# Reordering the facts store, the gathers, the second half of the shared expert and the sum of the choices in a mixture-of-experts block

**Profile.** The page is one execution under the profiler, slowest core; times in us unless marked ns, Lnnn a source line. Parts: engine busy times, 40 slices in busy tenths (PEclk is TensorE's granted clock), DMA queues, the critical chain, the costliest instruction groups (busy, mean ns, idle before and its releaser), DMA issues. The chain is left out here.

```text
span 584.8 us, 10669 instructions
## 1 busy us (share of the span) xinstructions
PE 433.1 (74%) x3248; PEld 248.9 (43%) x3248; DVE 313.5 (54%) x1323; ACT 224.3 (38%) x607; POOL 131.3 (22%) x243
## 2 busy tenths in 40 slices
PE   2964887966807959999999999966953887976800
PEld 2722433522304536666666666644711532622300
DVE  5352213333449965888888888857441213232448
ACT  1320011111204556988888888855320011111200
POOL 1002112233454420111111111000002112233455
PEclk9986888987957975999999999999685878887955
DMA  8999999997472069980020000000893366697275
GB/s 253 333 363 388 329 352 356 354 346 271 146 319 121 0 240 357 361 284 1 0 72 2 0 0 1 0 2 0 291 362 102 135 207 199 241 370 262 74 296 216
DMA packets 39178, 117.05 MB, mean 200 GB/s; under 512 B 4482, under 2 KB 24036, under 8 KB 34532
## 3 DMA queue, kind: packets, MB, share of 16 engines
q1 hardware_dynamic: 33476, 105.02, 51.0%
q0 software_dynamic: 3584, 10.51, 5.4%
q10 hardware_dynamic: 2080, 1.06, 0.7%
HBM read 95.58 MB, written 20.98 MB: 199 GB/s over the span
## 5 line engine op out<-in xcount | busy, mean ns | idle before, releaser
L1178 PE MATMUL bank<-ident,at_probs 128*128 128x128 f32 x384 | 65.8, 292 | 7.1 <-ACT at_probsT L1032 4.2
L492 POOL DMA_INDIRECT choice_table<-ff_y,ff_scatter_index x32 | 32.4, 1012 | 155.1 <-ACT ff_y L557 155.1
L1043 ACT ACTIVATE at_probs<-scratch,at_neg_max 128x256 f32<-128x256 f32 x128 | 63.3, 494 | 0.0
L676 DVE TENSOR_TENSOR ff_h<-bank,ff_gsilu 128x176 f32<-128x176 f32 x32 | 10.9, 341 | 97.3 <-ACT ff_gsilu L550 97.3
L1167 PE MATMUL bank<-at_qkT 32*128 32x256 f32 (+1 forms) x512 | 61.3, 365 | 2.0 <-DVE at_neg_max L1108 2.0
L550 ACT ACTIVATE ff_gsilu<-bank 128x176 f32<-128x176 f32 x32 | 10.1, 317 | 134.3 <-PE bank L817 134.3
L1108 DVE CUSTOM_DVE_ANT_0 scratch<-bank,at_bias,at_neg_offset 128x256 f32<-128x256 f32 x128 | 61.4, 480 | 0.1
L1041 ACT ACTIVATE at_probs<-scratch,at_neg_max 128x128 f32<-128x128 f32 x128 | 50.4, 394 | 27.6 <-DVE at_neg_max L1108 24.8
L1178 PEld LDWEIGHTS bank<-ident,at_probs 128*128 128x128 f32 x384 | 41.4, 144 | 38.7 <-DVE at_probsT L1076 14.3
L1106 DVE CUSTOM_DVE_ANT_0 scratch<-bank,at_bias,at_neg_offset 128x128 f32<-128x128 f32 x128 | 44.7, 349 | 24.4 <-issue 19.2
L480 POOL DMA_INDIRECT ff_xg<-token_rows,ff_gather_index x32 | 33.1, 1034 | 104.3 <-DMA token_rows<-ff_facts 95.1
(11 more groups left out here) (164 smaller groups left out, 784.8 us busy)
## 6 DMA issues: line engine op xcount, KB each, us to landing
w_wide<-in_w_gu SPq DMA_DIRECT2D x16, 1408.0 KB, 11.3
choice_table<-zeros SPq DMA_DIRECT2D x16, 768.0 KB, 10.1
scratch<-in_w_gu SPq DMA_DIRECT2D x8, 1408.0 KB, 11.4
ff_w_wide<-in_w_gu SPq DMA_DIRECT2D x8, 1408.0 KB, 15.9
w_wide<-in_w_lo SPq DMA_DIRECT2D x16, 512.0 KB, 11.9
scratch<-choice_table SPq DMA_DIRECT2D x8, 768.0 KB, 6.5
ff_w_wide<-choice_table SPq DMA_DIRECT2D x8, 768.0 KB, 11.8
scratch<-in_w_lo SPq DMA_DIRECT2D x8, 512.0 KB, 12.3
```

Of the source, the lines that this page charges most:

```text
L492: pool.indirect_dma_start(out=w.table, out_offset=bass.IndirectOffsetOnAxis(ap=scatter_index[:, n:n + 1], axis=0), in_=y[:, n % YBUFS, :], ...
L1043: act.activation(probs[:, k, P:P + S], neg_scores[:, k % 4, P:P + S], ACT.Exp, bias=neg_max[:, k, 1:2], scale=-1.0).then_inc(exp_done, 1)
L1178: ins = pe.transpose(probs_banks[a][:, j * P:j * P + P], probs[:, (2 * p + a) % 8, j * P:j * P + P], m.ident[:, :])
```

**Old kernel.**

| what | value |
|---|---|
| time, median of 3 runs (lowest to highest) | 585.57 us (585.29 to 586.35) |
| the profiled execution: its own time, and its span | 586.56 us, 584.8 us |
| PE busy | 433.1 us (74%) |
| DVE busy | 313.5 us (54%) |
| ACT busy | 224.3 us (38%) |
| POOL busy | 131.3 us (22%) |
| granted TensorE clock, mean over the span | 0.855 |
| DMA traffic | 117.05 MB, mean 200 GB/s |
| facts stores, from issue to landing | 9.8 us in the first feed-forward, 17.3 us in the second |

**Reference program.**

```python
def moe(x, gate_w, w_gate, w_up, w_down):      # x: [1024, 256], E = 64, K = 6, I = 176, CAP = 32
    scores = softmax(x @ gate_w.T)
    topk_w, topk_i = top_k(scores, K)
    # each expert takes its first CAP tokens, in token order; later ones are dropped
    buf = zeros((E, CAP + 1, H)).at[flat_i, slot].set(x[token_ids])
    g = einsum('ech,ehi->eci', buf, w_gate)
    u = einsum('ech,ehi->eci', buf, w_up)
    y = einsum('eci,eih->ech', silu(g) * u, w_down)
    return (y[flat_i, slot] * (flat_w * valid)[:, None]).reshape(T, K, H).sum(axis=1)

def ffn(x, ...):
    return moe(x, ...) + (silu(x @ sw_gate) * (x @ sw_up)) @ sw_down   # shared expert, inner width 352

x = x + 0.5 * ffn(layernorm(x))
x = x + attention(layernorm(x))
x = x + 0.5 * ffn(layernorm(x))
```

**Modification.** The store of the facts moves from ScalarE's DMA queue to SyncE's program, where it stands behind the stores of `xn` and the loads of a few chunks (chunks 0 to 2 in the first feed-forward, chunks 4 and 5 in the second) and ahead of the zeroing of the table and of the other loads of the ring. GpSimd issues gather n + 4 before scatter n - 1, where it used to issue it after scatter n. The three `shared_up` parts of the second half of the shared expert go from rounds 1, 2 and 3 to rounds 5, 7 and 9 of TensorE's program, and its `shared_down` from round 4 to round 11, with the parts of ScalarE and VectorE to match. The sum of the six choices and the residual is done by VectorE alone (four instructions a tile: one of 768 columns, three of 256), where GpSimd did two of the additions. Two renamings of semaphores are left out of the diff.

```diff
@@ -416,14 +416,17 @@
                 load(1)
             for t in range(NT):
                 store_xn(t)
+            early_loads = range(2, 3) if first else range(KEPT, KEPT + 2)
+            for n in early_loads:
+                load(n)
+            sp.wait_ge(rsum_ready, 1)
+            sp.wait_ge(rank_ready, 1)
+            sp.wait_ge(expl_ready, NT)
+            sp.dma_start(row_tiles[:, :, DM:ROW], facts[:, :, :]).then_inc(facts_stored, 16)
             if first:
-                load(2)
                 zero_table(sp, w, m, range(NT), table_zeroed)
-                for n in range(3, RING):
-                    load(n)
-            else:
-                for n in range(KEPT, RING):
-                    load(n)
+            for n in range(early_loads.stop, RING):
+                load(n)
             for n in range(RING, NC):
                 sp.wait_ge(y_psum, n + 1 - RING)
                 load(n)
@@ -482,9 +485,7 @@
                     in_offset=bass.IndirectOffsetOnAxis(ap=gather_index[:, n:n + 1], axis=0),
                     bounds_check=T, oob_is_err=False).then_inc(gathered[n % AHEAD], 16)
 
-            for n in range(AHEAD):
-                gather(n)
-            for n in range(NC):
+            def scatter(n):
                 pool.wait_ge(y_ready, n + 1)
                 pool.wait_ge(scatter_ready, n + 1)
                 if n == 0:
@@ -493,17 +494,15 @@
                     out=w.table, out_offset=bass.IndirectOffsetOnAxis(ap=scatter_index[:, n:n + 1], axis=0),
                     in_=y[:, n % YBUFS, :], in_offset=None,
                     bounds_check=T * TOPK - 1, oob_is_err=False).then_inc(scattered[n % YBUFS], 16)
+
+            for n in range(AHEAD):
+                gather(n)
+            for n in range(NC):
                 if n + AHEAD < NC:
                     gather(n + AHEAD)
-
-
-            pool.wait_ge(sh_added, 4)
-            for t in range(NT):
-                pool.wait_ge(choices_loaded[t], 16)
-                fifth, sixth = (choice_rows[t][:, k * DM:(k + 1) * DM] for k in (4, 5))
-                pool.tensor_tensor(fifth, fifth, sixth, ALU.add).then_inc(last_pair_ready, 1)
-                pool.wait_ge(last_pair_ready, t + 1)
-                pool.tensor_tensor(fifth, fifth, m.x[:, t, :], ALU.add).then_inc(last_x_ready, 1)
+                if n > 0:
+                    scatter(n - 1)
+            scatter(NC - 1)
             if first:
                 pool.wait_ge(x_ready, NT)
                 pool.memset(padded_qk(m), 0.0).then_inc(pad_ready, 1)
@@ -527,10 +526,6 @@
             act.activation(left_out[:, :], rank_bank[:, :], ACT.Relu, bias=1.0, scale=-1.0).then_inc(left_out_ready, 1)
             act.wait_ge(rank_psum, 1)
             act.copy(facts[:, :, E:2 * E], rank_bank[:, :].rearrange("p (t e) -> p t e", e=E)).then_inc(rank_ready, 1)
-            act.wait_ge(rsum_ready, 1)
-            act.wait_ge(rank_ready, 1)
-            act.wait_ge(expl_ready, NT)
-            act.dma_start(row_tiles[:, :, DM:ROW], facts[:, :, :]).then_inc(facts_stored, 16)
 
             def shared_silu(k):
                 act.wait_ge(sh_up_psum, k + 1)
@@ -561,8 +556,8 @@
                 gate(n)
                 if n > 0:
                     weigh(n - 1)
-                if 1 <= n <= 3:
-                    shared_silu(2 + n)
+                if n in (6, 8, 10):
+                    shared_silu(n // 2)
             weigh(NC - 1)
             if first:
                 project_tiles_scalar(act, m, after, qkv_psum, qkv_copied)
@@ -697,11 +692,11 @@
                 take_hidden(n)
                 if n + 1 < NC:
                     slot_facts(n + 1)
-                if n == 1:
+                if n == 0:
                     shared_add(0)
-                if 2 <= n <= 4:
-                    shared_hidden(1 + n)
-                if n == 6:
+                if n in (6, 8, 10):
+                    shared_hidden(n // 2)
+                if n == 12:
                     shared_add(1)
 
 
@@ -709,13 +704,14 @@
             for t in range(NT):
                 vec.wait_ge(choices_loaded[t], 16)
                 rows = choice_rows[t]
-                vec.tensor_tensor(rows[:, 0:2 * DM], rows[:, 0:2 * DM], rows[:, 2 * DM:4 * DM], ALU.add)\
+                vec.tensor_tensor(rows[:, 0:3 * DM], rows[:, 0:3 * DM], rows[:, 3 * DM:6 * DM], ALU.add)\
                    .then_inc(threes_ready, 1)
                 vec.wait_ge(threes_ready, t + 1)
+                vec.tensor_tensor(m.x[:, t, :], m.x[:, t, :], rows[:, 2 * DM:3 * DM], ALU.add).then_inc(third_ready, 1)
                 vec.tensor_tensor(rows[:, 0:DM], rows[:, 0:DM], rows[:, DM:2 * DM], ALU.add).then_inc(total_ready, 1)
+                vec.wait_ge(third_ready, t + 1)
                 vec.wait_ge(total_ready, t + 1)
-                vec.wait_ge(last_x_ready, t + 1)
-                vec.tensor_tensor(m.x[:, t, :], rows[:, 0:DM], rows[:, 4 * DM:5 * DM], ALU.add).then_inc(x_ready, 1)
+                vec.tensor_tensor(m.x[:, t, :], m.x[:, t, :], rows[:, 0:DM], ALU.add).then_inc(x_ready, 1)
                 if first:
                     vec.wait_ge(x_ready, t + 1)
                     norm_tile_moments(vec, m, after, t)
@@ -854,9 +850,9 @@
                 hidden(n)
                 if n == 0:
                     shared_down(0)
-                if 1 <= n <= 3:
-                    shared_up(2 + n)
-                if n == 4:
+                if n in (5, 7, 9):
+                    shared_up((n + 1) // 2)
+                if n == 11:
                     shared_down(1)
             down(NC - 1)
             if first:
```

More of the change, by code:

```diff
@@ L357, in feed_forward @@
          sh_up_psum, sh_silu_ready, sh_hT_ready, sh_y_psum, sh_added, xgT_psum, xgT_ready, gu_psum, silu_ready,
-         h_ready, hT_psum, hT_ready, y_psum, y_ready, last_pair_ready, last_x_ready, threes_ready, total_ready,
+         h_ready, hT_psum, hT_ready, y_psum, y_ready, threes_ready, third_ready, total_ready,
          x_ready, out_stored, qkv_psum, qkv_copied, sin_done, cos_done, qk_ready, pad_ready, staged) = [
@@ L365, in feed_forward @@
                  "sh_up_psum sh_silu_ready sh_hT_ready sh_y_psum sh_added xgT_psum xgT_ready gu_psum silu_ready "
-                 "h_ready hT_psum hT_ready y_psum y_ready last_pair_ready last_x_ready threes_ready total_ready "
+                 "h_ready hT_psum hT_ready y_psum y_ready threes_ready third_ready total_ready "
                  "x_ready out_stored qkv_psum qkv_copied sin_done cos_done qk_ready pad_ready staged").split()]
```

**Effect.** The kernel now needs 5.9% less time.

| | before | after |
|---|---|---|
| time, median (lowest to highest) | 585.43 us (581.18 to 586.35, 4 runs) | 551.08 us (547.63 to 557.79, 4 runs) |
| ratio of the times | | 0.9407, 95% interval 0.9332 to 0.9481 |
| profiled execution: its time, and its span | 586.56 us, 584.8 us | 550.0 us, 548.3 us |
| PE busy | 433.1 us | 420.3 us |
| POOL busy | 131.3 us | 102.5 us |

The account below looks back on a forecast made before the run. DMA engines were taken to limit the first feed-forward, the late facts store and TensorE's waits the second. Gains of 18 us (second stage), 4 us (first) and 2 us (sum) make 24 us: 562 us, range 553 to 571.

Parts of the forecast that it names:

- the size of the gain in the rounds of the second stage: Second feed-forward's rounds: hiding the gather TensorE waits 8.9 us for, with shorter waits around the shared parts, counted as 10 us.
- the mechanism given for the placement: Second feed-forward's rounds: moving the shared expert's second half frees slots earlier, so loads are back to back sooner; within the 10 us.
- the hidden gathers: Second feed-forward: the gather TensorE waits 8.9 us for is issued up to two rounds earlier and should be hidden.
- the facts store: Second feed-forward: with only two chunks ahead, the store lands 10 to 12 us earlier, leaving about 8 us gain.
- the first stage: First feed-forward, DMA engines full until about 140 us: rounds starting 7 us earlier finish closer to the last load, 4 us.
- the sum: Final additions: VectorE alone needs 2.2 us a tile against 2.8; gain 2 us in second stage, about 0 in first.
- The way to the other side: SyncE's wait runs first-stage DMA engines dry by 10 us and gather waits become weight waits: 590 us; slower 0.04.

**Why the prediction named the right direction and too small a gain.**

**The main cause.** The new placement of the second half of the shared expert, with VectorE's additions of its first half one round earlier, is worth 16 to 21 of the 34 us, by the two ways of isolating it. With that alone in the kernel before, the time fell from 585.5 to 564.7 us; with it alone undone in the changed kernel, it rose from 551.1 to 566.6 us. The placement removes two things. One is a dependence between neighbours: in consecutive rounds the second and third `shared_up` and `shared_down` each had to wait until VectorE had multiplied the part before, which VectorE did only after a round's other work. In the second feed-forward TensorE waited 3.8 us ahead of the two `shared_up` parts and 1.7 us ahead of `shared_down`. The other is the wait of 2.8 us ahead of the first of these `shared_up` parts, for VectorE's additions of the first half (`shared_add(0)`): the change moves them from behind round 1 to behind round 0. With the additions there and that part still in round 1, the parts spaced, the wait was absent, so the earlier additions are enough to remove it. The three waits for multiplications and this one are 8.3 us in all, and the clock granted to TensorE was 0.80 over that stretch. After the change those waits are zero and the clock over the corresponding stretch is 1.00. The matmuls of that `shared_up` line show what this does to one instruction. Minimum, median and maximum in ns in the stretch from 440 to 520 us, before:

```profile
L754 PE MATMUL bank<-xnT,sh_gate x12: 592/1057/1193, 464.8 to 488.9; 128*128 128x512 f32 x8, 128*96 128x512 f32 x4
L754 PE MATMUL bank<-xnT,sh_up x12: 592/737/1061, 468.4 to 491.6; 128*128 128x512 f32 x8, 128*96 128x512 f32 x4
```

and after:

```profile
L750 PE MATMUL bank<-xnT,sh_gate x12: 592/592/697, 464.7 to 486.3; 128*128 128x512 f32 x8, 128*96 128x512 f32 x4
L750 PE MATMUL bank<-xnT,sh_up x12: 592/592/592, 466.5 to 488.0; 128*128 128x512 f32 x8, 128*96 128x512 f32 x4
```

Identical matmuls cost 592 ns at 2.4 GHz and up to 1.06 to 1.19 us at 1.2 GHz.

Over all rounds of the second stage the same 664 matmuls went from 88.0 to 77.0 us, and of those 10.9 us undoing the placement took back 7.1 us, while undoing the order of the gathers took back 0.1 us. That the clock hangs on the waits is shown by where it falls: with the second half back in rounds 1 to 4, it was 0.50 to 0.57 over the 3.4 to 4.0 us behind each of the four waits for VectorE and 1.00 over the 39.6 us after them. In the kernel before it fell as well behind the two waits for gathers in the rounds (0.64 over 4.8 us and 0.50 over 5.2 us). By these clocks the two stretches cost, as an estimate, 4.3 us of matmul time, which is about the rest of the 10.9 us. The Trainium skill, in "TensorE: Matmul & The Clock Gate", section "A second HAM failure mode: psum-queue depth-cycling", describes a kernel whose short pauses between groups of matmuls make the clock alternate between its two levels, with a loss in throughput; there the pauses come with cycling through PSUM banks, in bf16. This case's trace agrees on the pauses, with another cause for them: waits for VectorE of 1.7 to 2.8 us each with a clock of 0.80, none with 1.00.

**Step that failed: the size of the gain in the rounds of the second stage (10 us forecast, 24.2 us measured).** The forecast counted waits and put the clock at nothing, though the page before showed it between 5 and 8 in most slices of that stage. 10.9 of the 24.2 us are the clock, and 13.2 us are idle time. That the idle time is near the 10 us counted is in part luck. The forecast took 8.9 us for one gather, which is the time that it took to land; TensorE waited 5.0 us for it and 3.7 us for another that the forecast did not price. What it left for the waits around the shared parts is about 1 us, and they were 8.3 us. Against these, 3.0 us of waiting for the last chunk of weights are new.

**Step that failed: the mechanism given for the placement.** The forecast said that moving the parts frees ring slots earlier, so that the loads are back to back sooner. The loads did move closer together (DMA share of the rounds 0.59 before, 0.80 after), but TensorE had waited for no chunk of weights in those rounds before, so earlier slots alone could save nothing there. With the parts early again (rounds 1, 3, 5, 7) but still spaced, and the additions still behind round 0, the kernel took 553.2 us, 2 us from the changed kernel and inside its spread: the late place adds nothing measurable to spacing with early additions. With the parts consecutive in rounds 5 to 8, and the additions again behind round 0, it took 556.3 us; 5.5 us of waits for VectorE were back, and the clock fell behind two of the three. Both kernels are 10 to 13 us better than the one with the parts in rounds 1 to 4, but that one also had the additions behind round 1, so these differences are not the worth of spacing or of lateness alone. The additions' own share is in them: 2.8 us of waiting in the second stage and, as an estimate from the granted clock of 0.57 over the 4.0 us behind it, 1.7 us of clock. No run has the parts in rounds 1 to 4 with the additions behind round 0, so how the rest divides stays open. So does the length of the low stretch behind the wait ahead of round 0, which was 3.4 to 10.2 us in these profiles and by the estimate moves the matmuls' time by up to 3.4 us.

**Held in kind: the hidden gathers.** TensorE's waits for gathers inside the rounds of the second stage were 8.7 us before and none after, as forecast. In the changed kernel, undoing the order alone cost 6 us (557.0 against 551.1 us, with intervals that overlap) and brought back 6.6 us of waits in six pieces; in the kernel before, the order alone gained 12 us (573.5 us). The changes overlap here too: 21 + 12 us alone, 16 + 6 us when undone.

**Overstated: the facts store (8 us forecast, 5.2 us measured).** No gather can start before the store of the facts has landed. It landed in 6.4 us instead of 17.3 us, a gain of 10.9 us as forecast. But the first gather then took 8.84 us to land where it had taken 3.21 us, since the two chunk loads that were held back now run beside it: the DMA share was 0.99 over those 8.9 us, and 0.28 beside the gather before. The Trainium skill, in "DMA: Bandwidth & Descriptors", section "Issuing engines are not separate DMA queues", says that transfers issued by different engines end up on the same 16 DMA engines and interleave. The trace agrees: issued by ScalarE, the store still took 17.3 us among SyncE's loads. The change moved it to SyncE and put two chunks fewer ahead of it at once, so that the smaller amount of loads is what shortened it is likely and not shown by itself.

**Held: the first stage and the sum.** The DMA engines limit the first stage: after the change TensorE waits 19.4 us in eight pieces there ahead of the matmuls that need a chunk of weights, where no such wait stood before. It gained 6.8 us against 4 us forecast: the rounds start 4.2 us earlier, where 7 us were assumed, and take 106.0 us for 108.6 us, with 3.5 us less in the matmuls and about 1 us more idle. The final part gained 2.3 us against 2; a tile costs VectorE 2.19 us (530.80 to 532.99 us in the chain) against the estimate of 2.2 us, and the stretch with the first stage's reading back and sum gained 1.7 us where nothing was expected. The store and the sum together can be read from two pairs of kernels that differ in only those two: the reordered gathers alone and the change without the placement (573.5 and 566.6 us, 6.9 us apart), the placement alone and the change without the reordered gathers (564.7 and 557.0 us, 7.7 us apart). The trace gives 5.2 + 2.3 us for their terms in the second stage alone; what they are worth in the first is not resolved.

**The way to the other side came in half, without its cost.** The forecast named two things that could cancel the gains. One was that SyncE, standing at the wait for the facts, lets the DMA engines run dry. It stood there for 11.7 us in the first stage and 9.5 us in the second, and the DMA share fell in the first stage from 1.02 to 0.66 between 30 and 35 us, as these rows show (busy us of the five engines, clock, DMA share, GB/s), before and after. At 219 for 351 GB/s that stretch loses 1.9 us of transfers (0.38 of 5 us), not 10 us, and the earlier start of the rounds outweighs it. The other was that waits for gathers become waits for weights. In the first stage they did: those for gathers, with the one ahead of round 0, fell from 18.5 to 5.1 us and those for VectorE around the shared parts went from 8.3 us to none, the 19.4 us for weights came in their place, and the idle time of the rounds stayed at 20 to 21 us. In the second stage only 3.0 us did.

```profile
30.00:35.00 5.00, 3.35 (x15) 1.54 (x13) 4.32 (x12) 1.52 (x2) 0.00 (x0) 1.00 1.02 351
```

```profile
30.00:35.00 5.00, 2.72 (x13) 1.18 (x11) 4.28 (x14) 2.63 (x4) 0.00 (x0) 1.00 0.66 219
```

**What to carry to other kernels.**

Where a side task is cut into parts that depend on each other through another engine, put a round of the main loop between the parts, and let the other engine do what the first part needs a round earlier: here the two together removed 8.3 us of short waits and most of the clock loss beside them. Price a wait of TensorE by its length and by what the clock does around it: compare the same instruction's duration in the stretch and at full clock, because in this case the clock was worth almost as much as the waits. The time that a transfer takes in the chain is not the time that an engine waits for it: a gather of 8.9 us cost TensorE 5.0 us of waiting. When a transfer is taken out of a crowd, look at what the crowd will then delay, here the first gather.

**What the hardware showed that was not expected.**

Waits of only 1.7 to 2.8 us, each followed by a busy round, were enough for the granted clock to be 0.80 over 39 us, while six waits for gathers adding up to 6.6 us in another order of the transfers left the mean clock of the rounds at 0.96. The sum of the waits does not tell the clock; their single lengths do better. In the rounds of the second stage of the seven profiles read here, TensorE waited 18 times for 1.7 to 5.0 us, and behind 17 of these waits the clock was 0.50 to 0.68 for the next few microseconds; the exception was one of 1.8 us, with 1.00 behind it. Behind the six waits of 0.6 to 1.1 us between busy rounds it stayed at 1.00. Of the 6.6 us, only the longest piece, 3.4 us, was followed by a fall (0.62 over 4.4 us); the five others had none. No run varied the length of a wait by itself, so this is what the rows show and not a rule.
